# Attention scores of four heads per call in four row groups and four PSUM banks; the transposed input and one half of the n-gram sums in the bank of q and k

## The chip, the cores and the metric

The kernel runs on one core of a Trainium2 chip. The metric is device time in microseconds of one execution; before the change its median is 372.62 us over three runs (371.1 to 374.38). The profile comes from one profiled execution, which has its own time of 372.6 us.

## The reference: what is computed

One layer of a small language model on 8 sequences of 256 byte tokens, model width 128, in float32:

```
h = tok(x)                                   # byte embedding + six hashed n-gram rows, then a linear layer
h = h + attn(layernorm(h), Wq, Wk, Wv, Wo)   # 8 heads of 16 features, causal, Taylor feature map
h = h + ffn(layernorm(h), Wr, W1, b1, W2, b2)# 8 experts, 512 wide, each takes its best 1024 of 2048 tokens
```

The Taylor map of q and k makes the attention weight of a pair a quadratic in q.k. The kernel computes it as such: a score q.k for each head, a square of (1 + score/4) on ScalarE, plus one, times a causal mask on VectorE; the sum over keys and the denominator come out of one matmul with v and a column of ones. The experts' choice of tokens needs the softmax over all tokens, so the experts' weighting comes only after the last sequence's router.

## The kernel before

The program has one stream of instructions for each engine, in program order, with semaphores between them. It has two stages.

**Attention, sequence by sequence.** A body(n, ...) handles on every engine one step n = 0 to 7: it attends for sequence n, does the front of sequence n+1 (encode, layernorm, transpose, q, k and v), sums the gathered n-gram rows of sequence n+2, and does the tail of sequence n-1 (division, output projection, layernorm, transpose, router). The argument `front` is false in body 7 (there is no sequence 8), `sums` is false in bodies 6 and 7, and `tail` is false in body 0.

- GpSimd issues the n-gram gathers: 12 indirect DMAs for each sequence, six for each half of 128 tokens (L410), into two buffers of rows. A gather for sequence n and half a waits until sum_rows(n-2, a) is done.
- TensorE's `sum_rows(n, u, par, a)` (L1059 to 1070) waits for the six gathers of a half and adds their rows with 6 matmuls by diagonal matrices into `ps_sums[a]`; ScalarE's copy_sums takes that to SBUF, and `encode` needs both halves. Half 1 waits first for `xt_ready`, since its bank (0) is that of the transposed input `ps_xt`.
- `scores(n, g)` (L1097) computes two heads, 2g and 2g+1, for g = 0 to 3. A head has 16 features, padded by zeroed neighbours to 32 rows; head h uses the rows from 32*(h%4) of q_t and k_t, so two neighbouring heads lie in two row groups of the array. A head's score goes into bank 5 + h%3, in one product of 256 columns and one of 128. All matmuls of float32 appear as two records of a weight load and a product each.
- ScalarE squares the scores (`square`, L505, two heads a call), VectorE masks them (`weigh`, L771), and TensorE's `attend(n, q)` (L1114) takes four heads at a time, in four column groups.
- `project(n)` writes q and k into bank 2 (`ps_qk`) and v into bank 1. ScalarE copies q and the even heads' k (`qk_copies`), then VectorE the odd heads' k (`odd_keys`, which sets `odd_ready`).

VectorE's order in a body is: division of n-1, layernorm of n+1 (front_norm), weigh 0, weigh 1, one-hot of n+2, weigh 2, layernorm of n-1 (tail_norm), weigh 3, odd_keys of n+1, low part of n-1, v of n+1. ScalarE's is: square 0, root, square 1, copy of y, copy of the sums' half 0, square 2, copy of the transposed input (xt_copy), square 3, copies of q and k, root, copy of the sums' half 1, copies for the router, copy of the attention's output.

**Experts.** 32 steps (8 experts, 4 chunks of 512 tokens), each with 12 matmuls of 512 columns into the hidden layer (`hidden`, four blocks f in the order 2, 3, 0, 1, each in a bank of `ps_hid`) and 12 out of it. The first step's hidden blocks are issued early: block 2 in body 6, and 3, 0 and 1 in body 7, between the steps of attention.

Of the kernel before, what the change touches and what calls it, by code (L numbers as in the profile page):

```python
# [13 lines left out]
P = 128  # L14
D = 128
BATCH, SEQ = 8, 256
# [7 lines left out]
HEADS, FEAT = 8, 16  # L24
# [17 lines left out]
def lm_layer(nc, windows, x_flat, table, gates, byte_emb_t, enc_byte_t, enc_ngram_t, b_enc,  # L42
             wq_t, wk_t, wv_t, wo_t, w_router, w1, b1_t, w2, b2_t, out):
    ctx = ExitStack()
    with ctx:
        def sb(name, shape, dt=F32):
            return ctx.enter_context(nc.sbuf_tensor(name, shape, dt))
# [50 lines left out]
        q_t = sb("q_t", [P, SEQ])  # L98
        k_t = sb("k_t", [P, 2, SEQ])
# [66 lines left out]
        psum = ctx.enter_context(nc.psum_tensor("psum", [P, 8, 512], F32))  # L166

        def halves(ap):
            return ap.rearrange("p (a d) -> p a d", a=HALVES)
# [2 lines left out]

        ps_xt = psum[:, 0, 0:SEQ]
        ps_sums = [psum[:, 3, 0:P], psum[:, 0, 0:P]]
        ps_h = halves(psum[:, 1, 0:SEQ])
        ps_qk = halves(psum[:, 2, :])

# [12 lines left out]
        ps_yt = psum[:, 4, 0:SEQ]  # L192

        def ps_score(h):
            return psum[:, 5 + h % 3, :]


        SQUARED = {0: -1, 1: 0, 2: -2} | {h: h - 2 for h in range(3, HEADS)}
        ps_table = psum[0:BYTES, 7, 0:D]

        ps_hid = {f: psum[:, bank, :] for f, bank in ((2, 0), (3, 1), (0, 2), (1, 7))}
        ps_out = [psum[:, bank, :] for bank in (5, 6)]

        ps_key = psum[:, 3, 0:TILES * EXPERTS]
# [5 lines left out]
        def sem_set(*names):  # L210
            return {n: sem(n) for n in names}

        s = sem_set(

            "in_windows", "in_xbc", "in_gates", "in_enc", "in_wqkv", "in_wo", "in_ffn",

            "apart", "masks", "pool_chain", "dve_chain", "gate_exp", "diags", "table_mm",
            "table_ready", "index_ready",

            "onehot_ready", "h_mm", "front_chain", "stats_ready",  # L220
            "std_ready", "xn_ready", "xt_mm", "xt_ready", "qk_mm", "v_mm", "sides_ready",
# [28 lines left out]
        def used(count):  # L250

            return not isinstance(count, int) or count > 0
# [34 lines left out]
        ORDER = (2, 3, 0, 1)  # L287

        def in_psum(k, f):

            return not isinstance(k, int) or f < 2
# [754 lines left out]
        def _(pe):  # L1046
            mm = nc.tensor.matmul

            def half(a):
                return slice(a * P, (a + 1) * P)  # L1050
# [8 lines left out]
            def sum_rows(n, u, par, a):  # L1059


                if a and used(n):
                    pe.wait_ge(s["xt_ready"], n)
                if not a and used(n - 2):
                    pe.wait_ge(s["log_ready"], n - 2)
                pe.wait_ge(rows_landed[par][a], 16 * NG * (u + 1))
                for k in range(NG):
                    ins = mm(ps_sums[a], rows[:, par, a * NG + k, :], gate_diag[:, a, k, :],  # L1068
                             start=k == 0, stop=k == NG - 1)
                ins.then_inc(sums_mm[a], 1)  # L1070

            def encode(n):
                for a in range(HALVES):
                    pe.wait_ge(sums_ready[a], n + 1)
                pe.wait_ge(s["onehot_ready"], n + 1)
                if used(n):
                    pe.wait_ge(s["v_ready"], n)
                for a in range(HALVES):
                    mm(ps_h[:, a, :], mean_t[:, half(a)], encn[:], start=True, stop=False)
                    ins = mm(ps_h[:, a, :], onehot[:, half(a)], byte_table[:], start=False, stop=True)  # L1080
                ins.then_inc(s["h_mm"], 1)

            def transpose_x(n):
                pe.wait_ge(s["xn_ready"], n + 1)
                for a in range(HALVES):
                    ins = nc.tensor.transpose(ps_xt[:, half(a)], xn[:, a, :], ident[:])
                ins.then_inc(s["xt_mm"], 1)
# [6 lines left out]
                    ins = mm(ps_v[:, a, :], xn_t[:, half(a)], wv[:], start=True, stop=True)  # L1094
                ins.then_inc(s["v_mm"], 1)

            def scores(n, g):  # L1097

                if g == 0:
                    pe.wait_ge(s["q_ready"], n + 1)  # L1100
                    pe.wait_ge(s["even_ready"], n + 1)
                if g == 2:
                    pe.wait_ge(s["odd_ready"], n + 1)
                for h in (2 * g, 2 * g + 1):
                    if used(n * HEADS + SQUARED[h]):
                        pe.wait_ge(s["sq_ready"], n * HEADS + SQUARED[h])
                    o = ps_score(h).rearrange("p (x q) -> p x q", q=P)[:, 0:3:2, :]
                    row = slice(32 * (h % 4), 32 * (h % 4 + 1))
                    q, k = q_t[row, :], k_t[row, h // 4, :]
                    mm(o, k[:, half(0)], q, start=True, stop=True)  # L1110
                    mm(ps_score(h)[:, P:2 * P], k[:, half(1)], q[:, half(1)],  # L1111
                       start=True, stop=True).then_inc(s["s_mm"], 1)

            def attend(n, q):  # L1114
# [16 lines left out]
            def transpose_o(n):  # L1131

                pe.wait_ge(s["o_copied"], n + 1)
                for a in range(HALVES):
                    for q in range(2):
                        ins = nc.tensor.transpose(psum[:, 4, (2 * a + q) * P:(2 * a + q + 1) * P],
                                                  o_t[:, q * SEQ + a * P:q * SEQ + (a + 1) * P], ident[:])
                ins.then_inc(s["u_mm"], 1)

            def transpose_y(n):  # L1140
                pe.wait_ge(s["y_ready"], n + 1)
                for a in range(HALVES):
                    ins = nc.tensor.transpose(ps_yt[:, half(a)], y[:, a, :], ident[:])
                ins.then_inc(s["yt_mm"], 1)

            def output_project(n):
                pe.wait_ge(s["yt_ready"], n + 1)

                pe.wait_ge(s["log_ready"], n + 1)
                pe.wait_ge(sums_ready[0], min(n + 4, BATCH) if isinstance(n, int) else n + 4)  # L1150
                for a in range(HALVES):
                    ins = mm(ps_y[:, a, :], y_t[:, half(a)], wo[:], start=True, stop=True)
                ins.then_inc(s["y_mm"], 1)
# [15 lines left out]
            def products(o, wh, wl, xh, xl, first, last):  # L1169

                mm(o, wh, xh, start=first, stop=False)  # L1171
                mm(o, wl, xh, start=False, stop=False)  # L1172
                return mm(o, wh, xl, start=False, stop=last)  # L1173

            def hidden(e, par, c, f):

                k = e * CHUNKS + c
                if c == 0 and f == ORDER[0]:
                    pe.wait_ge(s["w_split"], e + 1)

                if used(k) and in_psum(k, f):
                    pe.wait_ge(low_ready[f], k)
                elif used(k):
                    pe.wait_ge(gelu_ready[f], k)
                t = slice(c * CHUNK, (c + 1) * CHUNK)
                products(ps_hid[f], w1_hi[:, par, half(f)], w1_lo[:, par, half(f)],
                         x_hi[:, t], x_lo[:, t], True, True).then_inc(s["hid_mm"], 1)
# [13 lines left out]

            def body(n, u, par, sums, front, tail):
                scores(n, 0)
                if tail:
                    transpose_o(n - 1)
                if front:
                    encode(n + 1)
                scores(n, 1)
                if tail:
                    transpose_y(n - 1)  # L1210
                if sums:
                    sum_rows(n + 2, u + 1, par, 0)
                scores(n, 2)
                if front:
                    transpose_x(n + 1)
                if tail:
                    output_project(n - 1)
                if not front:
                    hidden(0, 0, 0, ORDER[1])
                scores(n, 3)  # L1220
                if front:
                    project(n + 1)
                attend(n, 0)
                if sums:
                    sum_rows(n + 2, u + 1, par, 1)
                if not sums:

                    hidden(0, 0, 0, ORDER[0 if front else 2])
                if tail:
                    transpose_x2(n - 1)  # L1230
                attend(n, 1)
                if not front:
                    hidden(0, 0, 0, ORDER[3])
                if tail:
                    router(n - 1)

            def tail_only():
# [9 lines left out]
                router(BATCH - 1)  # L1247

            steps(pe, front_only, body, tail_only)


# [140 lines left out]
```

## Time and profile before

| what | value |
|---|---|
| median of 3 runs | 372.62 us (371.1 to 374.38) |
| the profiled execution | 372.6 us |
| its span, first to last instruction | 370.9 us |
| mean granted TensorE clock (1 is 2.4 GHz) | 0.951 |
| attention stage, bodies 0 to 7 with the tail | about 42 to 179 us of the span |
| expert stage | about 179 us to the end |

The span is 1.7 us shorter than the execution's time; that rest lies outside the instructions. A row of the timeline gives a group's start and length in us from the span's start; a trailing bracket is the idle time of its engine before it and what ended that. Records of neighbouring matmuls overlap, so the time that a group takes on TensorE is read from its start to the next group's start.

### The profile page before, as it was taken

To read this page: it belongs to the slowest core of one execution; us is meant where nothing else is said; L and a number is where in the kernel's file an instruction comes from. 1 tells how busy PE (TensorE), PEld (TensorE's weight loads), DVE (VectorE), ACT (ScalarE), POOL (GpSimd) and SP (SyncE) were. 2 spreads that over 40 slices of the span, in tenths; PEclk is the share of its full clock that TensorE was granted. 3 is DMA by queue.
4 is the path that set the end of the run, shared out by engine and by line. 5 is a ranking of instruction groups with operands and counts; after the bars stand their busy time and mean duration, and the time that the engine had idled before them with its cause. 6 is when DMAs were issued, how large, how long until landed. Compare 5 with 4: busy or idle time off the path is not lost.

```text
span 370.9 us, 5708 instructions
## 1 busy us (share of the span) xinstructions
PE 316.8 (85%) x1790; PEld 245.8 (66%) x1790; DVE 241.6 (65%) x590; ACT 212.4 (57%) x419; POOL 223.8 (60%) x237
## 2 busy tenths in 40 slices
PE   1036988999999989976889979979999999999995
PEld 0034866767867767643667757757878888888884
DVE  6912155358757656654499898884167787787793
ACT  1202243336545444456977758757779688788860
POOL 7787777777777710012475777757746648474561
PEclk9998889599999997998999999989999999999998
DMA  5552212112111200000000010200634203820003
GB/s 121 167 158 50 54 47 58 50 50 52 50 50 50 57 16 2 1 3 0 0 2 0 16 43 0 57 1 2 243 132 171 57 0 108 316 86 0 0 2 113
DMA packets 14504, 22.10 MB, mean 60 GB/s; under 512 B 2897, under 2 KB 10578, under 8 KB 13394
## 3 DMA queue, kind: packets, MB, share of 16 engines
q1 hardware_dynamic: 11410, 15.53, 12.7%
q0 software_dynamic: 3072, 6.30, 6.7%
q8 instruction: 11, 0.18, 0.2%
q14 instruction: 11, 0.09, 0.1%
HBM read 20.70 MB, written 1.11 MB: 59 GB/s over the span
## 4 chain that ended last, share of the span: by engine, by line
PE 46%; POOL 23%; DVE 10%; issue 10%; ACT 7%; DMA 2%; DVEq 0%; ACTq 0%; POOLq 0%
POOL arena L410 21%; PE psum L1171 12%; PE psum L1172 11%; PE psum L1173 11%; DVE cnt L908 2%; PE psum L1110 2%; ACT psum L613 2%; PE psum L1068 2%; DVE ge L901 2%; DMA arena<-in_table,index 2%; ACT hid_hi L606 2%; ACT hid L613 1%; POOL hid_lo L455 1%; PE psum L1128 1%; DVE hid_lo L858 1%
## 5 line engine op out<-in xcount | busy, mean ns | idle before, releaser
L410 POOL DMA_INDIRECT arena<-in_table,index x96 | 95.9, 999 | 29.7 <-issue 28.3
L858 DVE TENSOR_TENSOR hid_lo<-psum,hid_hi 128x512 fp32r<-128x512 f32 x96 | 62.9, 686 | 43.5 <-ACT psum L613 43.4
L606 ACT ACTIVATE hid_hi<-psum,b_e 128x512 fp32r<-128x512 f32 x80 | 55.8, 697 | 17.1 <-PE psum L1173 16.8
L613 ACT ACTIVATE psum<-psum,b_e 128x512 f32<-128x512 f32 x96 | 63.0, 670 | 0.0
L1171 PE MATMUL psum<-x_hi,w_hi 128*128 128x512 f32 x128 | 52.2, 408 | 2.2 <-DVE hid_lo L858 1.0
L1171 PE MATMUL psum<-hid_hi,w_hi 128*128 128x512 f32 x128 | 52.3, 409 | 0.0
L1172 PE MATMUL psum<-hid_hi,w_lo 128*128 128x512 f32 x128 | 51.1, 399 | 0.0
L1173 PE MATMUL psum<-hid_lo,w_hi 128*128 128x512 f32 x128 | 50.8, 397 | 0.0
L1172 PE MATMUL psum<-x_hi,w_lo 128*128 128x512 f32 x128 | 50.6, 396 | 0.0
L1173 PE MATMUL psum<-x_lo,w_hi 128*128 128x512 f32 x128 | 50.5, 395 | 0.0
L1068 PE MATMUL psum<-arena 128*128 128x128 f32 x192 | 30.1, 319 | 20.2 <-DMA arena<-in_table,index 20.2
L455 POOL TENSOR_TENSOR hid_lo<-hid,hid_hi 128x512 fp32r<-128x512 f32 x32 | 42.7, 1335 | 2.6
L1068 PEld LDWEIGHTS psum<-arena 128*128 128x128 f32 x192 | 27.7, 228 | 22.5 <-issue 18.8
L452 POOL CAST hid_hi<-hid 128x512 fp32r<-128x512 f32 x32 | 20.4, 637 | 30.2 <-ACT hid L613 30.2
L510 ACT ACTIVATE arena<-psum 128x384 f32<-128x384 f32 x64 | 27.8, 486 | 16.1 <-PE psum L1111 16.1
L482 POOL TENSOR_TENSOR acc<-acc,held_part 128x512 f32<-128x512 f32 x16 | 20.7, 1291 | 21.3 <-DVE held_part L1006 21.3
L1171 PEld LDWEIGHTS psum<-x_hi,w_hi 128*128 128x128 f32 x128 | 24.2, 189 | 10.6 <-DVE hid_lo L858 2.8
L468 POOL TENSOR_TENSOR acc<-acc,part 128x512 f32<-128x512 f32 x16 | 20.6, 1288 | 16.3 <-DVE part L969 16.3
L1171 PEld LDWEIGHTS psum<-hid_hi,w_hi 128*128 128x128 f32 x128 | 24.5, 192 | 6.0 <-issue 0.8
L1173 PEld LDWEIGHTS psum<-hid_lo,w_hi 128*128 128x128 f32 x128 | 24.7, 193 | 5.5
L1173 PEld LDWEIGHTS psum<-x_lo,w_hi 128*128 128x128 f32 x128 | 24.1, 188 | 5.9
L1172 PEld LDWEIGHTS psum<-hid_hi,w_lo 128*128 128x128 f32 x128 | 24.7, 193 | 4.9
(171 smaller groups left out, 539.9 us busy)
## 6 DMA issues: line engine op xcount, KB each, us to landing
w_bc<-weights_scratch SPq DMA_DIRECT2D x8, 1024.0 KB, 8.2
w_in<-in_w SPq DMA_DIRECT2D x18, 256.0 KB, 3.2
arena<-in_table,index POOLq DMA_INDIRECT x96, 2.5
out<-w_bc SPq DMA_DIRECT2D x4, 256.0 KB, 2.3
w_bc<-in_x_flat SPq DMA_DIRECT2D x1, 512.0 KB, 5.7
w_bc<-weights_scratch SPq DMA_DIRECT2D x1, 256.0 KB, 4.5
win_i<-in_windows SPq DMA_DIRECT2D x1, 64.0 KB, 1.9
encb<-in_enc_byte_t SPq DMA_DIRECT2D x1, 64.0 KB
```

What stands on the lines that cost most here:

```text
L410: nc.gpsimd.indirect_dma_start(rows[:, n % 2, a * NG + k, :], None, table, bass.IndirectOffsetOnAxis(ap=index[:, n * HALVES + a, k:k + 1], ...
L455: nc.gpsimd.tensor_tensor(hid_lo[:, c % 2, f, :], hid[:, f - 2, :], hid_hi[:, c % 2, f, :].bitcast(F32), ALU.subtract)\
L468: nc.gpsimd.tensor_tensor(a, a, part[:, c % 2, :], ALU.add).then_inc(s["acc_ready"], 1)
L482: nc.gpsimd.tensor_tensor(a, a, held_part[:, c % 2, :], ALU.add)\
L510: nc.scalar.activation(probs[:, g, j, :], ps_score(2 * g + j)[:, 0:3 * P], ACT.Square, bias=1.0, scale=0.25).then_inc(s["sq_ready"], 1)
L606: nc.scalar.activation(hid_hi[:, c % 2, f, :], ps_hid[f], ACT.Gelu, bias=bias)
L613: nc.scalar.activation(g, ps_hid[f], ACT.Gelu, bias=bias).then_inc(gelu_ready[f], 1)
L858: V.tensor_tensor(hid_lo[:, c % 2, f, :], ps_hid[f], hid_hi[:, c % 2, f, :].bitcast(F32), ALU.subtract)\
L1068: ins = mm(ps_sums[a], rows[:, par, a * NG + k, :], gate_diag[:, a, k, :], start=k == 0, stop=k == NG - 1)
L1171: mm(o, wh, xh, start=first, stop=False)
L1172: mm(o, wl, xh, start=False, stop=False)
L1173: return mm(o, wh, xl, start=False, stop=last)
```

## The change

`scores` is called twice in a body in place of four times. Each call takes four heads, in the four row groups and in four banks (5, 6, 7 and 0): first the four products of 256 columns, then the four of 128. A head waits for the square of the head four before it, which used its bank. The calls after `encode` and after `output_project` are gone; the second call stands after sum_rows of half 0.

Bank 0 is made free for this: the transposed input and half 1 of the sums move into bank 2, that of q and k. Half 1 of the sums therefore waits for `odd_ready` of the sequence whose q and k are still read from the bank, in place of `xt_ready`. The hidden blocks' banks are exchanged, and the first step's four hidden blocks all stand in body 7: block 2 after the output projection, 3 after the first attend, 0 and 1 after the second.

```diff
-        ps_xt = psum[:, 0, 0:SEQ]
-        ps_sums = [psum[:, 3, 0:P], psum[:, 0, 0:P]]
+        ps_xt = psum[:, 2, 0:SEQ]
+        ps_sums = [psum[:, 3, 0:P], psum[:, 2, 0:P]]
...
         def ps_score(h):
-            return psum[:, 5 + h % 3, :]
-
-
-        SQUARED = {0: -1, 1: 0, 2: -2} | {h: h - 2 for h in range(3, HEADS)}
+            return psum[:, (5, 6, 7, 0)[h % 4], :]
+
...
-        ps_hid = {f: psum[:, bank, :] for f, bank in ((2, 0), (3, 1), (0, 2), (1, 7))}
+        ps_hid = {f: psum[:, bank, :] for f, bank in ((2, 1), (3, 2), (0, 0), (1, 7))}
...
                 if a and used(n):
-                    pe.wait_ge(s["xt_ready"], n)
+                    pe.wait_ge(s["odd_ready"], n)
...
-            def scores(n, g):
-
-                if g == 0:
-                    pe.wait_ge(s["q_ready"], n + 1)
-                    pe.wait_ge(s["even_ready"], n + 1)
-                if g == 2:
-                    pe.wait_ge(s["odd_ready"], n + 1)
-                for h in (2 * g, 2 * g + 1):
-                    if used(n * HEADS + SQUARED[h]):
-                        pe.wait_ge(s["sq_ready"], n * HEADS + SQUARED[h])
-                    o = ps_score(h).rearrange("p (x q) -> p x q", q=P)[:, 0:3:2, :]
+            def scores(n, q):
+
+                pe.wait_ge(s["q_ready"], n + 1)
+                pe.wait_ge((s["even_ready"], s["odd_ready"])[q], n + 1)
+                heads = range(4 * q, 4 * q + 4)
+                for h in heads:
+                    if used(n * HEADS + h - 3):
+                        pe.wait_ge(s["sq_ready"], n * HEADS + h - 3)
                     row = slice(32 * (h % 4), 32 * (h % 4 + 1))
-                    q, k = q_t[row, :], k_t[row, h // 4, :]
-                    mm(o, k[:, half(0)], q, start=True, stop=True)
-                    mm(ps_score(h)[:, P:2 * P], k[:, half(1)], q[:, half(1)],
+                    mm(ps_score(h).rearrange("p (x q) -> p x q", q=P)[:, 0:3:2, :],
+                       k_t[row, q, half(0)], q_t[row, :], start=True, stop=True)
+                for h in heads:
+                    row = slice(32 * (h % 4), 32 * (h % 4 + 1))
+                    mm(ps_score(h)[:, P:2 * P], k_t[row, q, half(1)], q_t[row, half(1)],
                        start=True, stop=True).then_inc(s["s_mm"], 1)
...
                 if front:
                     encode(n + 1)
-                scores(n, 1)
                 if tail:
                     transpose_y(n - 1)
                 if sums:
                     sum_rows(n + 2, u + 1, par, 0)
-                scores(n, 2)
+                scores(n, 1)
                 if front:
                     transpose_x(n + 1)
                 if tail:
                     output_project(n - 1)
                 if not front:
-                    hidden(0, 0, 0, ORDER[1])
-                scores(n, 3)
+                    hidden(0, 0, 0, ORDER[0])
                 if front:
                     project(n + 1)
                 attend(n, 0)
                 if sums:
                     sum_rows(n + 2, u + 1, par, 1)
-                if not sums:
-
-                    hidden(0, 0, 0, ORDER[0 if front else 2])
+                if not front:
+                    hidden(0, 0, 0, ORDER[1])
                 if tail:
                     transpose_x2(n - 1)
                 attend(n, 1)
                 if not front:
+                    hidden(0, 0, 0, ORDER[2])
                     hidden(0, 0, 0, ORDER[3])
                 if tail:
                     router(n - 1)
```

## Rows read from the trace of the kernel before

**Rows 1.** The page: granted TensorE clock in 40 equal slices, tenths of full.

```profile
PEclk9998889599999997998999999989999999999998
```

**Rows 2.** Busy time by stretch: us, then PE, PEld, DVE, ACT, POOL busy, PEclk, DMA.

```profile
93.10:107.20 14.10, 13.46 (x122) 10.53 (x122) 10.15 (x34) 7.18 (x20) 11.05 (x11) 1.00 0.19 51
143.00:149.80 6.80, 6.80 (x37) 4.77 (x36) 4.56 (x17) 2.06 (x7) 0.00 (x0) 0.50 0.01 2
```

**Rows 3.** The page's groups of instructions: the gathers, busy and mean, idle before.

```profile
L410 POOL DMA_INDIRECT arena<-in_table,index x96 | 95.9, 999 | 29.7 <-issue 28.3
```

**Rows 4.** Timeline of TensorE: body 3, with the starts of bodies 2 and 4.

```profile
78.81 0.71 PE L1110 MATMUL psum<-q_t,k_t 32*128 32x256 f32 x4
...
93.09 0.71 PE L1110 MATMUL psum<-q_t,k_t 32*128 32x256 f32 x4
...
93.95 0.66 PE L1136 MATMUL psum<-ident,o_t 128*128 128x128 f32 x4
...
96.01 0.71 PE L1110 MATMUL psum<-q_t,k_t 32*128 32x256 f32 x4
...
97.14 1.50 PE L1068 MATMUL psum<-arena 128*128 128x128 f32 x12
98.57 0.71 PE L1110 MATMUL psum<-q_t,k_t 32*128 32x256 f32 x4
...
101.11 0.70 PE L1091 MATMUL psum<-xn_t,wq 128*128 128x256 f32 x2
...
102.61 0.86 PE L1128 MATMUL psum<-arena,v_a 128*32 128x256 f32 x16
103.40 1.61 PE L1068 MATMUL psum<-arena 128*128 128x128 f32 x12
...
106.65 0.59 PE L1167 MATMUL psum<-xn_t,wr 128*8 128x256 f32 x2 [0.64 <-DVE x_lo L808]
107.17 0.71 PE L1110 MATMUL psum<-q_t,k_t 32*128 32x256 f32 x4
```

**Rows 5.** Timeline of VectorE in body 3: statistics, weigh 0 and 2, residual, odd_keys.

```profile
96.23 0.49 DVE L730 BATCH_NORM_STATS2 stats<-psum 128x6 f32<-128x128 f32 x2 [0.67 <-PE psum L1080]
...
98.52 0.68 DVE L775 SCALAR_TENSOR_TENSOR arena<-arena,tri 128x512 f32<-128x512 f32 x1
...
100.51 0.68 DVE L775 SCALAR_TENSOR_TENSOR arena<-arena,tri 128x512 f32<-128x512 f32 x1
...
101.31 0.40 DVE L799 TENSOR_TENSOR h<-h,psum 128x256 f32 x1
...
104.75 0.48 DVE L761 TENSOR_SCALAR k_t<-psum,of_side 128x256 f32<-128x256 f32 x1
```

**Rows 6.** Timeline of ScalarE in body 3: squares of heads 2 and 3.

```profile
97.47 0.85 ACT L510 ACTIVATE arena<-psum 128x384 f32<-128x384 f32 x2
```

**Rows 7.** Timeline of TensorE: stands before sums and in the search.

```profile
47.16 2.72 PE L1068 MATMUL psum<-arena 128*128 128x128 f32 x12 [1.21 <-DMA arena<-in_table,index]
...
63.95 2.45 PE L1068 MATMUL psum<-arena 128*128 128x128 f32 x12 [1.80 <-DMA arena<-in_table,index]
...
244.66 0.20 PE L1263 MATMUL psum<-cnt,ones_bf 128*128 128x56 bf16 x1 [2.31 <-DVE cnt L908]
```

**Rows 8.** Timeline of TensorE: first calls of bodies 6 and 7, an attend of each, a hidden block.

```profile
136.73 0.71 PE L1110 MATMUL psum<-q_t,k_t 32*128 32x256 f32 x4
...
147.97 1.51 PE L1128 MATMUL psum<-arena,v_a 128*32 128x256 f32 x16
...
152.59 0.71 PE L1110 MATMUL psum<-q_t,k_t 32*128 32x256 f32 x4
...
161.80 0.86 PE L1128 MATMUL psum<-arena,v_a 128*32 128x256 f32 x16 [0.36 <-DVE arena L780]
162.59 0.50 PE L1171 MATMUL psum<-x_hi,w_hi 128*128 128x512 f32 x1
...
163.49 0.60 PE L1167 MATMUL psum<-xn_t,wr 128*8 128x256 f32 x2
```

## The prediction

> **What bounds the kernel now.** I began with the granted clock, since a fall of it stretches whatever stands on TensorE. It is near full nearly everywhere; the slice from 65 to 74 us is the deepest dip, and those around 47, 143, 173 and 245 us are shallower [rows 1]. The expert stage isn't touched but for the names of its banks, so I looked at the bodies of the attention stage.
>
> Two clocks run there. GpSimd issues 96 gathers, each 1.00 us with 0.31 us between them, nearly all of that its own issue time [rows 3]: 1.31 us, or 15.7 us for a sequence's twelve. TensorE needs less: body 3 takes 107.17 - 93.09 = 14.08 us, of which it is busy 13.46 [rows 2, 4]. So before, TensorE catches up with the gathers, and they pace the stage until the last sum; then bodies 6 and 7 run at the length of their own chains, 15.86 us for body 6 and 9.21 from body 7's first call to its second attend [rows 8].
>
> The reader should look at a third thing in body 3. VectorE is busy from the layernorm of n+1 to odd_keys without a gap worth naming [rows 5]. Counted from the end of encode (96.01 [rows 4], where TensorE goes on to the next scores): statistics at +0.22, weigh 0 at +2.51, weigh 2 at +4.50, the residual at +5.30, odd_keys at +8.74, its end at +9.22 [rows 5]. In this body odd_keys ends at 105.23, 1.83 us after TensorE began the sums of half 1 at 103.40 [rows 4]. Nothing waits for it: those sums are what TensorE does meanwhile.
>
> **The change, part by part.** All times are from a body's start, its first call of scores.
>
> *Two heads become four.* A call of two heads takes 0.86 us (93.09 to 93.95) [rows 4]. A head has 384 columns in two records each, 768 column passes; project has 1,536 column passes, as many as two heads, and takes 1.50 us (101.11 to 102.61). So the two heads already overlap. Four may cost between 0.86 us (all overlap) and 1.72 (pair after pair). I take 0.90: attend, with four heads of 384 columns in four column groups, takes 0.79 us (102.61 to 103.40) [rows 4], so four groups at once is what this array does. This removes 4 x 0.86 - 2 x 0.90 = 1.64 us of TensorE's work from each body.
>
> The Trainium skill (TensorE: Matmul & The Clock Gate, section Part 3, "The cost: per-tile semaphore tail") has something against it: increments at the end of matmuls that run together serialize, some 26 ns each, with 5 ns for each tile. By that page two more heads would add an estimated 0.06 us to a call, and the sum below would be some 0.4 us longer over the six bodies from 2 to 7.
>
> *The half of the sums in bank 2.* sum_rows(n+2, 1) now waits for odd_keys(n+1) of the same body. What queues behind it on TensorE is transpose_x2, the second attend, the router and the next body; ScalarE's copy_sums of half 1 and, behind that, its copies for the router wait with it. I walk body 3 again. The first call ends at 0.90; transposes and encode take 96.01 - 93.95 = 2.06 and end at 2.96. The transposes of y (0.27, from 97.14 - 96.01 - 0.86) and the sums of half 0 (1.43) end at 4.66 [rows 4]. The second call must wait for the squares of heads 2 and 3, which ended 98.32 - 96.01 = 2.31 after encode [rows 6], so at 5.27; it ends at 6.2. transpose_x and output_project (101.11 - 98.57 - 2 x 0.86 = 0.82 [rows 4]) end at 7.0, about when xt_copy does (behind the squares of heads 4 and 5, 0.85 for the two [rows 6]); project runs 7.1 to 8.6, attend to 9.4. Then the engine stands. VectorE's chain is unchanged: encode ends at 2.96, odd_keys at 2.96 + 9.22 = 12.18, the sums start at 12.2. From there all runs as it did from 103.40: 107.17 - 103.40 = 3.77 us to the next body [rows 4]. A body is thus 12.2 + 3.77 = 15.97 us in place of 14.08, with a new stand of 2.8 us, although TensorE has 1.64 us less to do. The saved work was never last on this chain; the overlap of sums and odd_keys was.
>
> Bodies 0 and 1 I leave alone: their sums wait for landed gathers (47.16 and 63.95 [rows 7]), and half of body 1 runs at half level. Bodies 2 to 5 took 136.73 - 78.81 = 57.92 us [rows 4, 8] and now take 4 x 15.97 = 63.88: **+5.96 us**. That is above the gathers' 15.7 us a sequence, so the chain paces the stage. The gathers aren't blocked by it: between the gathers of a half and the next into the same buffer lie 18 others, 18 x 1.31 = 23.6 us [rows 3], and the sums come 6 us later at most.
>
> *Body 6* has no sums and no one-hot, so nothing on TensorE waits for odd_keys. weigh 2 follows weigh 1 at 7.07 (two weighs of 0.80 from 5.47), odd_keys comes 0.80 + 3.44 later at 11.31, attend runs from 11.36 to 12.16, and the router's copies and low part behind the transposes end at about 13.0, against 15.86: **-2.86 us**. That 15.86 held a half-level stretch of 6.8 us [rows 2] and the hidden block that moves away.
>
> *Body 7* gets its calls earlier but still has to go through the division, the squares, weigh 2, the residual and weigh 3 in this order: its second attend comes at about 9.1 (before 161.80 - 152.59 = 9.21 [rows 8]). The hidden blocks stand in gaps of that chain, but for block 0, 0.90 us (162.59 to 163.49 [rows 8]), now behind the second attend together with block 1; ScalarE's table load for gelu covers it, and without that cover it costs 0.9. I take **-0.1 us**. The bank names of the expert stage change no order: 0.
>
> *The clock.* From 40 us on TensorE stood seven times for more than 1 us, the first before 47.16 (1.21 us), the last before 244.66 (2.31) [rows 7]. Behind four of them the clock went to half level, 1.2 GHz: in the slices at 47, 65, 173 and 245 us [rows 1, 7]; behind three, all of them after 175 us, it stayed. The change puts a stand of 2.8 us into each of bodies 2 to 5. I take a fall behind two of the four. A fall there hits the transposes, attend and router: attend's group is 1.51 us at half level and 0.86 at full [rows 4, 8], +0.65, and the router's 0.52 doubles to about 1.0, so +1.1 us each: **+2.2 us**; ends 0 (none) and, with four and one in body 6 (+0.9), +5.3.
>
> *Sum.* 372.6 + 5.96 - 2.86 - 0.1 + 2.2 = **377.8 us**, against the profiled execution's 372.6, which is the median too (372.62).
>
> **The rivals.**
>
> 1. The clock holds. Without falls the sum is 375.6 us, +0.8%, and with body 1's half-level stretch shortened 375.0. For it: three of the seven stands cost nothing.
>
> 2. Half level lasts, or the groups don't overlap. If the clock stays low past the end of the body, the next first call, transposes and encode run at half level too, 0.90 + 2.06 = 2.96 us more, so two falls cost 2 x 4.06 and the sum is 383.7. If four row groups don't overlap, the change doesn't do what it says: a first call costs 0.82 us more, ahead of VectorE's chain, 4.9 over six bodies, 382.7. Against the second stands attend's 0.79 us [rows 4]. I count 381 to 386 as this case.
>
> 3. Part of the wait is hidden. Weigh 2 and 3 get their squares from calls that end earlier, and the 3.44 us from residual to odd_keys hold a root on ScalarE and back. If that brings odd_keys 0.3 to 1.0 us forward, a body takes 15.0 to 15.7 us: 372.6 - 57.92 - 2.96 plus four bodies, 371.7 to 374.5 without falls.
>
> 4. Faster. If odd_keys comes 1.9 us earlier or more, a body is no longer than the 14.08 us before, the gathers hold the last sum where it is, and only body 6's -2.86 and body 7's -0.1 are left: 369.6 us. It decides from an odd_keys that ends by 10.3 after the body's start. Against 3 and 4 stands that VectorE has no gap to give up in that chain, and the chain's start, encode, doesn't move [rows 4, 5].
>
> **How the numbers follow.** A measurement of this kernel can tell about 1% from no change: its three runs span 0.9%. Chances: the forecast's mechanism with falls (376.7 to 381) 0.42; rival 1 (374.5 to 376.7) 0.19; rival 2 0.13; rival 3 0.15; rival 4 0.11. For a range that holds 8 in 10 I leave out rival 4's lower part and rival 2's upper part: 370.5 to 383. Slower by over 1% is over 376.3: the forecast's case, rival 2 and a little of rival 1, 0.57; faster by over 1% is under 368.9: the lower part of rival 4, 0.07; the rest, 0.36, lies within 1%.
>
> **What would show it.** In the profile after: a call of four heads of about 0.9 us; in bodies 2 to 5 sum_rows of half 1 standing about 2.8 us for odd_keys (VectorE L761 as releaser); a body of about 16 us from first call to first call; body 6's first call near 143 to 145 us; POOL still without waits for sums; half-level slices between 90 and 140 us. I would be wrong if sum_rows of half 1 waits for landed gathers as before, if body 6 begins at 137 us, or if calls of scores take 1.7 us.

## The result, and the profile after

The changed kernel takes 380.23 us (median, 379.12 to 381.23) against 372.09 for the kernel before, timed in turn with it on one chip: a ratio of 1.022, interval 1.018 to 1.026. It is slower. On a second chip the ratio was 1.017 (1.012 to 1.021). The profiled execution of after took 379.12 us with a span of 377.4, against 372.6 and 370.9: both are 6.5 us longer. The medians are 8.1 us apart; the profiled execution of after was the fastest of its four, so its trace accounts for 6.5 of them.

I went from the outside in: the clock, the starts of the bodies, then one body. First the page's row of the granted clock in 40 slices of after, to be held against [rows 1]:

```profile
PEclk9997888999989888799899999989999999999999
```

A slice is 377.4 / 40 = 9.4 us. The deep dip at 65 to 74 us [rows 1] is gone from its slice (the eighth, now 9). Between 104 and 160 us, where only the dip around 143 us stood before, there are now shallower ones at 104 to 113 us (the twelfth slice, 8), at 123 to 151 us (the fourteenth to sixteenth, 8) and at 151 to 160 us (7). Next, TensorE's timeline in after: the first call of each body from 2 on, inside body 2 what the prediction walked, the sums of half 1 in bodies 2 to 5, and body 7's second attend. In after L1104 is the product of 256 columns in `scores`, L1066 is `sum_rows`, L1084 `transpose_x`, L1125 `attend` and L1133 `transpose_o`, which stands right behind the first call.

```profile
76.59 0.71 PE L1104 MATMUL psum<-q_t,k_t 32*128 32x256 f32 x8
...
77.45 0.66 PE L1133 MATMUL psum<-ident,o_t 128*128 128x128 f32 x4
...
81.22 1.13 PE L1104 MATMUL psum<-q_t,k_t 32*128 32x256 f32 x7
...
82.72 0.44 PE L1084 MATMUL psum<-ident,xn 128*128 128x128 f32 x2
...
85.33 0.86 PE L1125 MATMUL psum<-arena,v_a 128*32 128x256 f32 x16
88.66 1.60 PE L1066 MATMUL psum<-arena 128*128 128x128 f32 x12 [2.48 <-DVE k_t L759]
...
104.94 2.83 PE L1066 MATMUL psum<-arena 128*128 128x128 f32 x12 [2.48 <-DVE k_t L759]
...
110.14 0.71 PE L1104 MATMUL psum<-q_t,k_t 32*128 32x256 f32 x8
...
122.22 2.93 PE L1066 MATMUL psum<-arena 128*128 128x128 f32 x12 [2.47 <-DVE k_t L759]
...
127.52 0.71 PE L1104 MATMUL psum<-q_t,k_t 32*128 32x256 f32 x8
...
139.61 2.93 PE L1066 MATMUL psum<-arena 128*128 128x128 f32 x12 [2.42 <-DVE k_t L759]
...
144.69 0.71 PE L1104 MATMUL psum<-q_t,k_t 32*128 32x256 f32 x8
...
149.60 1.17 PE L1104 MATMUL psum<-q_t,k_t 32*128 32x256 f32 x2 [0.92 <-ACT arena L508]
...
158.96 0.71 PE L1104 MATMUL psum<-q_t,k_t 32*128 32x256 f32 x8
...
168.17 0.86 PE L1125 MATMUL psum<-arena,v_a 128*32 128x256 f32 x16 [0.36 <-DVE arena L778]
```

Three things are to be seen. The call of four heads takes 77.45 - 76.59 = 0.86 us, as much as two heads took before [rows 4]. TensorE stands 2.4 to 2.5 us ahead of every half 1 of the sums, released by VectorE's `odd_keys` (k_t, L759). And the sums take 1.60 us in body 2 but 2.83 to 2.93 in bodies 3 to 5. Body 2 starts 2.2 us earlier than before, bodies 6 and 7 start 8.0 and 6.4 us later [rows 4, 8].

The stretches of after say why those sums are long. The columns are as in [rows 2]; the granted clock is the third value from the end. First bodies 2 to 5; then 3.4 us up to the end of body 3's stand and 3.4 us from there on (the sums start at 104.94); last the stretch in body 6:

```profile
76.59:92.64 16.05, 12.59 (x122) 9.67 (x121) 10.02 (x34) 6.99 (x20) 12.39 (x13) 1.00 0.20 49
92.64:110.14 17.50, 14.32 (x120) 11.20 (x120) 10.04 (x34) 7.05 (x20) 13.54 (x14) 0.90 0.21 49
110.14:127.52 17.38, 14.06 (x121) 11.03 (x120) 10.02 (x34) 7.05 (x20) 13.42 (x14) 0.90 0.20 50
127.52:144.69 17.17, 13.96 (x121) 11.04 (x120) 10.01 (x34) 7.05 (x20) 4.14 (x5) 0.90 0.08 21
...
101.70:105.10 3.40, 0.92 (x17) 0.48 (x18) 2.70 (x11) 0.52 (x2) 2.49 (x4) 1.00 0.19 45
105.10:108.50 3.40, 3.40 (x18) 2.90 (x22) 0.00 (x0) 0.54 (x2) 2.49 (x4) 0.50 0.22 52
...
149.50:156.30 6.80, 6.70 (x34) 5.48 (x38) 5.09 (x17) 3.56 (x11) 0.00 (x0) 0.50 0.00 0
```

Body 2 holds the clock (1.00) and takes 16.05 us. Each of bodies 3 to 5 takes 17.2 to 17.5 at a mean of 0.90: the level falls to 1.2 GHz as the stand ends and is back before the next body. At full level, in body 2, TensorE is busy for 12.59 us of 16.05, against 13.46 of 14.10 before [rows 2]: its work shrank, and the body grew.

Last, VectorE's timeline in body 2 of after, with the five instructions that [rows 5] show of body 3 before:

```profile
79.74 0.50 DVE L728 BATCH_NORM_STATS2 stats<-psum 128x6 f32<-128x128 f32 x2 [0.67 <-PE psum L1078]
...
82.02 0.68 DVE L773 SCALAR_TENSOR_TENSOR arena<-arena,tri 128x512 f32<-128x512 f32 x1
...
83.89 0.67 DVE L773 SCALAR_TENSOR_TENSOR arena<-arena,tri 128x512 f32<-128x512 f32 x1
...
84.69 0.40 DVE L797 TENSOR_TENSOR h<-h,psum 128x256 f32 x1
...
88.13 0.47 DVE L759 TENSOR_SCALAR k_t<-psum,of_side 128x256 f32<-128x256 f32 x1
```

From the start of the statistics to that of `odd_keys` are 8.39 us, against 8.52 before: the chain didn't move, and TensorE now waits for its end at 88.60, 12.01 us after the body's start.

### The profile page after: what moved, and what is told of

Same layout as the page of the kernel before. It is cut to its first block, busy times and chain, and to the rows that moved or that the text cites. A ratio compares the mean times of both kernels' runs of the same rounds, so it can differ in the third digit from the quotient of the medians.

```text
span 377.4 us, 5712 instructions
## 1 busy us (share of the span) xinstructions
PE 307.5 (81%) x1790; PEld 238.2 (63%) x1790; DVE 241.2 (64%) x590; ACT 211.8 (56%) x419; POOL 225.3 (60%) x237
## 4 chain that ended last, share of the span: by engine, by line
PE 47%; DVE 19%; POOL 13%; issue 9%; ACT 8%; DMA 1%; DVEq 0%; ACTq 0%; POOLq 0%
PE psum L1168 11%; PE psum L1170 11%; PE psum L1169 11%; POOL arena L408 11%; PE psum L1066 4%; DVE arena L773 3%; DVE cnt L906 2%; PE psum L1104 2%; ACT psum L611 2%; DVE ge L899 2%; ACT hid_hi L604 2%; DVE stats L728 1%; PE psum L1164 1%; DVE xn L744 1%; ACT hid L611 1%
## 5 line engine op out<-in xcount | busy, mean ns | idle before, releaser
L408 POOL DMA_INDIRECT arena<-in_table,index x96 | 97.3, 1014 | 29.7 <-issue 29.0
L1066 PE MATMUL psum<-arena 128*128 128x128 f32 x192 | 33.9, 345 | 32.2 <-DMA arena<-in_table,index 20.1
L1066 PEld LDWEIGHTS psum<-arena 128*128 128x128 f32 x192 | 31.0, 251 | 34.8 <-issue 15.3
L500 ACT ACTIVATE mean_t<-psum 128x128 f32<-128x128 f32 x16 | 4.5, 280 | 48.5 <-PE psum L1066 48.5
```

The costliest lines, as they stand in the source:

```text
L408: nc.gpsimd.indirect_dma_start(rows[:, n % 2, a * NG + k, :], None, table, bass.IndirectOffsetOnAxis(ap=index[:, n * HALVES + a, k:k + 1], ...
```

## The experiments

My theory: the shared bank makes the sums of half 1 wait for `odd_keys`, which sets a body's length (16 us), and the stand ahead of the sums draws falls of the clock on top. The rivals: the calls of four heads or the new order cost the time; the longer chain alone costs it, and the clock is a bystander. Runs 1 to 4 shared one chip (kernel before there 373.79 us), runs 5 to 8 another (373.43). Ratios are to the kernel before on the same chip.

**1. The sums of half 1 in bank 1** (`e1_sums_in_bank1`): the calls of four heads stay, the wait for `odd_keys` goes.

```diff
-        ps_sums = [psum[:, 3, 0:P], psum[:, 2, 0:P]]
+        ps_sums = [psum[:, 3, 0:P], psum[:, 1, 0:P]]
...
+                if isinstance(n, int) and n == 1:
+                    dve.wait_ge(sums_ready[1], 3)
...
-                    pe.wait_ge(s["odd_ready"], n)
+                    pe.wait_ge(s["xn_ready"], n)
+                if a and isinstance(n, int) and n == 1:
+                    pe.wait_ge(s["v_ready"], 1)
```

> The changed kernel, but half 1 of the sums goes into bank 1 (that of the encoded rows and v), behind xn_ready, which TensorE has waited for already; two waits in the first two steps keep bank 1 apart. The four-head calls, the bank of the transposed input and the hidden blocks stay as changed. Theory (the wait for odd_keys lengthens the body): the stand before the sums of half 1 is gone; a body's own chain is 13 to 14 us, so the gathers pace the stage again, body 6 starts at 136 to 138 us in place of 144.7, and the time is 369 to 373 us, ratio to before 0.99 to 1.00. Rival (four heads a call, the waits on their squares or the moved hidden blocks cost the time): body 6 still starts at 143 us or later and the time stays at 378 us or more.

Measured: 373.92 us, 1.002 (0.999 to 1.006), just above the expected range and far from the rival's 378. TensorE's timeline of this kernel (L1070 is `sum_rows`, L1108 the first products of `scores`): sums of half 1 in bodies 4 and 5, then body 6.

```profile
118.08 2.42 PE L1070 MATMUL psum<-arena 128*128 128x128 f32 x12 [2.08 <-DMA arena<-in_table,index]
...
133.78 1.57 PE L1070 MATMUL psum<-arena 128*128 128x128 f32 x12 [1.24 <-DMA arena<-in_table,index]
137.39 0.71 PE L1108 MATMUL psum<-q_t,k_t 32*128 32x256 f32 x8
```

The sums wait for landed gathers again, as they did before, and body 6 starts at 137.39 (136.73 before [rows 8], 144.69 in after). So the bank costs the time, and the calls of four heads none that this measurement can tell. Nor do they gain any: body 2 starts 3.7 us earlier (75.08 against 78.81), but TensorE then waits for the gathers, whose end sets the last sum. These stands can be followed by a fall too: the granted clock is half from 87.8 to 91.2 us and from 118.5 to 121.9, in bodies 2 and 4.

**2. The wait alone, in the kernel before** (`e2_before_with_wait`).

```diff
                     pe.wait_ge(s["xt_ready"], n)
+                    pe.wait_ge(s["odd_ready"], n)
```

> The kernel before with one line added: the sums of half 1 also wait for odd_ready. Scores stay two heads a call in three banks, the banks and hidden blocks stay as before. Theory: the wait alone makes a body 12.2 + 3.8 = 16 us or more in bodies 2 to 5 in place of 14.1 to 14.9, with the sums standing some 1 us less long than in the changed kernel since TensorE has more to do ahead of them; body 6 starts at 142 to 145 us and the time is 378 to 383 us, ratio 1.015 to 1.03. Rival (the calls of four heads cost the time): no change, 371 to 374 us.

Measured: 379.15 us, 1.011 (1.003 to 1.019). TensorE's timeline of this kernel (L1111 is the first product of a call of `scores`, L1069 `sum_rows`):

```profile
79.08 0.71 PE L1111 MATMUL psum<-q_t,k_t 32*128 32x256 f32 x4
...
91.31 1.58 PE L1069 MATMUL psum<-arena 128*128 128x128 f32 x12 [1.85 <-issue]
...
95.25 0.71 PE L1111 MATMUL psum<-q_t,k_t 32*128 32x256 f32 x4
...
107.50 2.30 PE L1069 MATMUL psum<-arena 128*128 128x128 f32 x12 [1.86 <-issue]
...
144.91 0.71 PE L1111 MATMUL psum<-q_t,k_t 32*128 32x256 f32 x4
...
157.79 0.71 PE L1111 MATMUL psum<-q_t,k_t 32*128 32x256 f32 x4
```

Two heads a call and the old banks, and the body is 95.25 - 79.08 = 16.17 us with a stand of 1.85; bodies 3 to 5 follow with 16.9, 16.9 and 15.9. The profile puts the stand down to "issue", but the added wait is the only edit. Two falls follow it (half level at 108.2 to 111.6 and 125.2 to 128.6 us). The time lies in the expected 378 to 383 us, the ratio below the expected 1.015. In this execution body 6 takes only 157.79 - 144.91 = 12.88 us, since its half-level stretch is gone.

**3. The stand filled** (`e4_filler`): the wait for `odd_keys` stays, and TensorE does four records of unused products meanwhile. They write a score bank, so they first wait for the last square of the body.

```diff
                 if sums:
+                    pe.wait_ge(s["sq_ready"], n * HEADS + HEADS)
+                    for _ in range(2):
+                        mm(psum[:, 5, :], ident[:], gate_diag[:, 0, 0:4, :], start=True, stop=True)
                     sum_rows(n + 2, u + 1, par, 1)
```

> The changed kernel with two matmuls of 128 x 512 float32 in front of the sums of half 1, into a score bank that is free then; their result is not used. They take some 1.7 us of the 2.8 us stand in bodies 0 to 5. Theory of the clock (a stand of 2.8 us lets the clock fall, and each fall adds 1.1 to 1.5 us to a body): with the stand cut to about 1 us no half-level stretch starts behind the sums, bodies 2 to 5 take 15.9 to 16.1 us each in place of 16.05, 17.50, 17.38 and 17.17, and the time falls by 3 to 4.5 us from the changed kernel's, to 375 to 377 us. Rival (the longer bodies 3 to 5 have another cause): bodies stay at 17 us or more, and the time at 379 us or more.

Measured: 374.34 us, 1.002 (0.998 to 1.006), a little below the expected 375 to 377, with bodies 2 to 5 of 16.11, 16.07, 15.97 and 15.87 us and no half level between 56 and 148 us. Body 6 takes 13.46 us, with half level from 148.1 to 151.6. The change alone hadn't run on this chip; runs 5 and 6 compare the two on another.

**4. VectorE's `odd_keys` first** (`e7_odd_keys_first`): another way to be rid of the stand, with nothing added.

```diff
                 weigh(n, 2)
+                if front:
+                    odd_keys(n + 1)
                 if tail:
                     tail_norm(n - 1)
                 weigh(n, 3)
-                if front:
-                    odd_keys(n + 1)
```

> The changed kernel, but VectorE does odd_keys before the layernorm of the sequence before and weigh 3, not after them; banks and waits stay. Theory (VectorE's queue up to odd_keys sets when the sums start): odd_keys ends about 9.6 us after a body's start in place of 12.1, the stand shrinks to under 0.5 us, a body's chain is 14.5 to 15 us, below the gathers' 15.7, body 6 starts at 136 to 139 us and the time is 370 to 374 us. Rival (sharing bank 2 costs by itself, or the four-head calls do): the time stays at 377 us or more.

Measured: 377.85 us, 1.010 (1.006 to 1.015): a miss, at the time that the rival named. TensorE's timeline of this kernel: the sums in body 2, body 6 from its start to its second attend, and body 7's start.

```profile
87.21 1.58 PE L1066 MATMUL psum<-arena 128*128 128x128 f32 x12 [1.09 <-DMA arena<-in_table,index]
...
138.57 0.71 PE L1104 MATMUL psum<-q_t,k_t 32*128 32x256 f32 x8
...
151.95 0.44 PE L1155 MATMUL psum<-ident,xn 128*128 128x128 f32 x2 [2.23 <-DVE xn L744]
152.75 1.51 PE L1125 MATMUL psum<-arena,v_a 128*32 128x256 f32 x16 [0.36 <-DVE arena L778]
...
155.02 1.10 PE L1104 MATMUL psum<-q_t,k_t 32*128 32x256 f32 x8
```

And VectorE's timeline of the same kernel in body 2, `odd_keys` behind weigh 2:

```profile
85.71 0.48 DVE L759 TENSOR_SCALAR k_t<-psum,of_side 128x256 f32<-128x256 f32 x1 [1.01 <-ACT k_t L524]
```

The sums' part came as expected: `odd_keys` ends at 86.19, 9.67 us after the body's start at 76.52, and the sums wait for gathers. Body 6 starts at 138.57 in place of 144.69. Part of the gain is lost in body 6, where the keys now stand ahead of the layernorm of n-1: transpose_x2 waits 2.23 us for it, the second attend is at half level behind that, and body 6 takes 16.45 us. The profiled execution, at 375.59 us, was the fastest of the four; what the others lost beyond that it doesn't show.

**5 and 6. The change again, beside the filled stand** (`a2_after_again`, unaltered, and `e4b_filler_again`).

> The changed kernel unaltered, on the same chip as the next three. 378 to 382 us, ratio to before 1.015 to 1.025: the yardstick for the others. Which bodies meet a half-level stretch may differ from the first profile; without one bodies 2 to 5 take 16.0 us, with one 17.2 to 17.5.

> The changed kernel with the two unused matmuls ahead of the sums of half 1, on the same chip as the unaltered one. Theory (the half-level stretches that start behind the stand are about half of the loss, the longer chain the rest): 373 to 376 us, 4 to 7 us below the unaltered kernel, bodies 2 to 5 at 15.9 to 16.1 us with no half-level stretch among them, body 6 starting 3 to 5 us later than before. Rival (the first comparison came from different chips): within 2 us of the unaltered kernel.

Measured on the same chip: 379.66 us for the change, 373.87 with the filler (1.002, 0.999 to 1.006). The stretches of bodies 2 to 5 and of body 6, first the unaltered change:

```profile
77.07:145.33 68.26, 54.74 (x481) 43.02 (x480) 40.31 (x136) 28.09 (x80) 42.24 (x43) 0.93 0.17 42
145.33:159.56 14.23, 12.87 (x97) 9.14 (x96) 10.03 (x33) 6.59 (x18) 0.00 (x0) 0.76 0.01 1
```

And the same two with the filled stand:

```profile
77.02:141.20 64.18, 58.51 (x498) 41.74 (x497) 40.18 (x136) 27.97 (x80) 44.66 (x43) 1.00 0.18 46
141.20:154.08 12.88, 10.28 (x97) 6.91 (x96) 9.84 (x33) 6.54 (x18) 0.00 (x0) 1.00 0.01 1
```

Both start body 2 at the same time. With more work on TensorE (498 records in place of 481) the clock stays at full level through both stretches; bodies 2 to 5 are 4.08 us shorter and body 6 1.35. The medians are 5.8 us apart, the two profiled executions 4.3 (379.73 and 375.41, the latter the slowest of its twelve). TensorE's timeline with the filler, in body 2 (L1222 is the unused work):

```profile
85.92 0.86 PE L1125 MATMUL psum<-arena,v_a 128*32 128x256 f32 x16
86.71 1.98 PE L1222 MATMUL psum<-arena,ident 128*128 128x512 f32 x4
89.25 1.60 PE L1066 MATMUL psum<-arena 128*128 128x128 f32 x12 [0.56 <-DVE k_t L759]
```

The sums still wait for k_t, 0.56 us, and a body still takes 64.18 / 4 = 16.05 us. So the clock is no bystander: held at full level, it wins back 5.8 of the 6.2 us that the change loses on this chip. Body 6's 1.35 us belong to that, though body 6 had its half-level stretch before the change as well [rows 2]. The chain's own part, 64.18 - 57.92 = 6.3 us over the kernel before, is mostly paid back on either side: body 2 starts 1.8 us earlier (77.02 against 78.81), and body 6 is 3.0 us shorter (12.88 against 15.86).

**7. Bank 1 and a filler in body 6** (`e5_bank1_filler6`): can run 1 be made faster than before by keeping the clock in body 6?

The edits of run 1, and:

```diff
+                if front and not sums:
+                    pe.wait_ge(s["log_ready"], n)
+                    for _ in range(2):
+                        mm(psum[:, 3, :], ident[:], gate_diag[:, 0, 0:4, :], start=True, stop=True)
                 scores(n, 1)
```

> The kernel with half 1 of the sums in bank 1, and in body 6 two unused matmuls of 128 x 512 float32 where TensorE waits for the squares of heads 2 and 3 ahead of the second call. Theory (what is left of the loss there is the half-level stretch in body 6): body 6 takes 12.9 to 13.3 us in place of 14.4 without a half-level stretch, and the time is 1 to 2 us below that of the kernel before, ratio 0.994 to 0.999. Rival (body 6 is held by VectorE's chain at either level): body 6 stays above 14 us, ratio 1.000 to 1.005.

Measured: 374.17 us, 1.002 (0.999 to 1.005): a miss. TensorE's timeline of this kernel, from body 5's sums to body 7:

```profile
135.80 2.47 PE L1070 MATMUL psum<-arena 128*128 128x128 f32 x12 [2.30 <-DMA arena<-in_table,index]
140.52 0.71 PE L1108 MATMUL psum<-q_t,k_t 32*128 32x256 f32 x8
...
153.41 0.71 PE L1108 MATMUL psum<-q_t,k_t 32*128 32x256 f32 x8
```

Body 6 takes 12.89 us, as expected, but starts 3.1 us later than in run 1: the last gathers ran later (the last one ended at 134.08 us, against 132.06), TensorE stood 2.30 us for them, and a fall came behind that stand (half level at 136.3 to 139.7). In this execution, what body 6 gained was lost ahead of it. The edit stands behind those gathers and can't have delayed them: the profiled execution here was the slowest of twelve (376.21 us), that of run 1 the fastest of ten (371.99). Why the median gains nothing stays open.

**8. `odd_keys` first in bodies 0 to 5 only** (`e7b_odd_first_to_body5`).

```diff
                 weigh(n, 2)
+                if sums:
+                    odd_keys(n + 1)
                 if tail:
                     tail_norm(n - 1)
                 weigh(n, 3)
-                if front:
+                if front and not sums:
                     odd_keys(n + 1)
```

> The changed kernel, odd_keys ahead of the layernorm of the sequence before in bodies 0 to 5 only, in its old place in body 6, where no sums wait for it. Theory (moving it in body 6 delayed weigh 3 and the second attend there by 2 us): body 6 takes 14 to 14.5 us in place of 16.45, bodies 2 to 5 as in the run before, and the time is 371 to 375 us, ratio 0.997 to 1.005. Rival (the loss that was left came from sharing bank 2 itself): ratio 1.008 or more, as in the run before.

Measured: 374.1 us, 1.003 (0.999 to 1.007), as expected. Body 6 takes 14.42 us (139.17 to 153.59) in place of 16.45, so 2.0 us of what run 4 lost lay there. The profiled executions are 1.8 us apart (373.78 and 375.59), the medians, from two chips, 3.75; the rest isn't shown. No version beat the kernel before: runs 1, 3, 6, 7 and 8 all lie at 1.002 to 1.003, with an interval that holds 1.

## Why the prediction was right, and what it mis-sized

The forecast was 377.8 us in a range of 370.5 to 383.0; the kernel took 380.23. The direction and the mechanism held. Two terms, the falls and body 6, came out slower than forecast by 3.0 us together, and one at which I had put nothing gave 2.2 us back, so that the sum came as near as it did is partly luck. From the two profiled executions, in us:

| step | forecast | measured |
|---|---|---|
| bodies 0 and 1 | 0 | 76.59 - 78.81 = -2.2 |
| bodies 2 to 5, chain at full clock | +5.96 | 4 x 16.05 - 57.92 = +6.3 |
| falls behind the stands | +2.2 | 17.50 + 17.38 + 17.17 - 3 x 16.05 = +3.9 |
| body 6 | -2.86 | 14.27 - 15.86 = -1.6 |
| body 7 to its second attend | -0.1 | 9.21 - 9.21 = 0.0 |
| sum | +5.2 | +6.4 (span: +6.5) |

*Four heads for the price of two.* Taken 0.90 us, measured 0.86; in body 2 the second call, which waits for squares, takes 82.72 - 81.22 = 1.50. The prediction's end of the second call at 6.2 us after the body's start came at 6.13. The Trainium skill (TensorE: Matmul & The Clock Gate, section Part 3, "The cost: per-tile semaphore tail") would by my estimate have added 0.06 us to a call. The trace agrees: the increments of two heads land 0.06 us apart (94.016 and 94.075 us in body 3 of before), those of four 0.13 us from first to last (77.517 to 77.645 in body 2 of after). But nothing on the chain waits for the last of them: TensorE's next group starts 0.86 us after the call's start in both kernels, and ScalarE's first square 0.95 us after it (94.04 - 93.09 and 77.54 - 76.59).

*The wait for `odd_keys`.* This is the step that decided, and it was right within 0.2 us: `odd_keys` ended at 12.01 us (forecast 12.18), the sums started at 12.07 (12.2), the body took 16.05 (15.97). The stand is 2.48 us in place of 2.8, since attend ends 0.2 us later than I had it. Run 1 shows that the cause is the bank, run 2 that the wait does the same by itself. GpSimd's gathers weren't blocked, as forecast: the last one ended at 132.88 us against 131.41 before.

*The clock.* This term was mis-sized: I took falls behind two of four stands at 1.1 us each; three came, at 1.45, 1.33 and 1.12 us over the body without one. The price came out near, but not for the reason given: I had the falls hit the transposes, attend and router. They hit the sums, which I had left out (1.60 us at full, 2.83 to 2.93 behind a fall), and the transposes behind them (0.38 us for the group in body 2, 0.54 to 0.63 in bodies 3 to 5). Attend was slower in body 3 alone (1.02 us, 0.86 to 0.87 in bodies 4 and 5), and the router, 0.59 us in all four, not at all. The second profile of the change (run 5) has three falls as well. That the stands draw them is shown by runs 3 and 6.

*Body 1.* I left it alone because its sums wait for gathers. That holds for half 0; half 1 waited for nothing before (it started at 75.04 us, right behind attend), and in after it stands 2.17 us for `odd_keys` like the others. The body was shorter all the same. Its half-level stretch went from 10.2 us (64.5 to 74.7) to 3.5 (64.1 to 67.6), and the body from 20.88 to 19.00 us. Rival 1 named the shorter stretch and gave it 0.6 us; the body became 1.88 us shorter. The two lost calls and the new stand are in that number too, so the stretch's own share isn't shown. Runs 1, 4, 5 and 7, which have the calls of four heads, have the short stretch too, and run 2, with two, the long one. In runs 3 and 6, with the filler, a stretch of some 10 us lies in body 0 instead. No run tells what in the new order does it.

*Body 6.* The walk was right for full level: the body takes 12.88 us in run 6, where the level holds (forecast 13.0). In after, half level lasts from 149.5 to 156.3 us, as long as before, and the body takes 14.27. The step that failed is what the 2.86 us were booked to. Run 2 keeps the old calls and the hidden block, and its body 6 at full level takes 12.88 us as well: at full level the change gains nothing there, and the forecast counted a half-level stretch as gone that nothing in the change removes. With such a stretch in both, the gain is 1.6 us.

*The rivals.* Rival 1 (the clock holds, 375.6) is what the filler makes of the change: 374.3 and 373.9 us. Rival 2 didn't come: the clock was back before each next body, and four heads took 0.86 us. Rivals 3 and 4 needed an earlier `odd_keys`. Runs 4 and 8 have one, in run 4 9.67 us after the body's start, under the 10.3 from which rival 4 was to decide: the sums did go back to the gathers, but the 369.6 us didn't come. In run 8 body 6 took 14.42 us instead of 13.0 and began at 139.17, 2.4 us later than before.

## What to carry to other kernels

Before a buffer moves into another's bank, ask who reads that bank last and where this reader stands in its engine's queue; here `odd_keys` is near the end of VectorE's, and a matmul that had been TensorE's work meanwhile became the thing that waits. Work saved on an engine that a slower stream paces is worth nothing by itself (run 1), and a stand put in its place can cost more than its length when the clock falls behind it: body 3 has 2.48 us of stand and takes 17.50 us, 3.4 more than before. Where a wait can't be removed, measure what the same wait costs with the engine kept busy.

## What the hardware showed that I had not expected

- Adding work made the kernel faster: four unused records, about 2 us of TensorE's time, in each stand of the sums took the change from 379.66 to 373.87 us on one chip, at a granted clock of 1.00 in place of 0.93 over bodies 2 to 5.
- Stands of nearly one length are not all followed by a fall. In after those of 2.48 us in bodies 2 and 3 differ: the first kept full level, the second was followed by 3.4 us at half. Which one falls stays open; run 5 had its first fall in body 2 and none in body 3.
- Four heads of 384 columns in four row groups and four banks take 0.86 us, no more than two heads in two row groups and two banks [rows 4].
